# Routed attention: score and maximum products through one ring of three PSUM bank pairs, one maximum pass for two heads

### Which function is being tuned?

```python
def gqa(x, wq, wk, wv, wo, n_kv):
    q = (x @ wq).reshape(B, S, N_HEADS, D_K).transpose(0, 2, 1, 3)      # 8 heads of 16
    k = (x @ wk).reshape(B, S, n_kv, D_K).transpose(0, 2, 1, 3)
    v = (x @ wv).reshape(B, S, n_kv, D_K).transpose(0, 2, 1, 3)
    k = jnp.repeat(k, groups, axis=1)
    v = jnp.repeat(v, groups, axis=1)
    scores = jnp.einsum('bhqd,bhkd->bhqk', q, k) / jnp.sqrt(jnp.float32(D_K))
    attn = jax.nn.softmax(scores, axis=-1)
    out = jnp.einsum('bhqk,bhkd->bhqd', attn, v)
    return out.transpose(0, 2, 1, 3).reshape(B, S, D_MODEL) @ wo
...
sel = jnp.argmax(jax.nn.softmax(relu(x.mean(axis=1) @ r_w1 + r_b1) @ r_w2 + r_b2, axis=-1), axis=-1)
h = h + gqa(layernorm(h), *params[sel], n_kv)
```

### What was edited?

Scores and maxima share one ordered list and one ring of three bank pairs (banks 0 to 5); bank 6 collects the values products and bank 7 alone serves the other steps. A maximum step is now for two heads: two products into two banks and one reduce over both. The queries are kept once, with both heads' rows; the two products of a pair read rows 0 to 63 and 64 to 113 of queries and keys. Shifts and query builds are one DVE instruction each where they were two, the values of the tokens pass through bank 7, and the shift of a stage stands at its last slots. The zeroing of the query copies is gone.

```diff
+def maxima(stage):
+    p, c = stage // NC, stage % NC
+    return [("max", g * NT + t, part) for g in (2 * p, 2 * p + 1) for t in range(3 * c, 3 * c + 3) for part in range(NC)]
+def shift(stage, n):
+    return [("shift", 2 * (stage // NC) + n, stage % NC)] if stage < STAGES2 else []
+def slot_items(m):
+    stages = [maxima(stage) for stage in range(STAGES2)] + [[], []]
+    items = []
+    if m < 0:
+        for k, item in enumerate(stages[0]):
+            items += [item] + ([("v", k // 6, 0)] if k % 6 == 5 else [])
+        ahead = stages[1][:AHEAD]
+        return items + ahead[:2] + shift(0, 0) + ahead[2:3] + shift(0, 1) + ahead[3:]
+    stage, r = m // NT, m % NT
+    if m < QUADS:
+        own = stages[stage + 1][AHEAD + 2 * r:AHEAD + 2 * r + 2] if r < 7 else stages[stage + 2][2 * r - 14:2 * r - 12]
+        items += [("score", 2 * m, 0)] + own[:1] + [("score", 2 * m + 1, 0)]
+        items += (shift(stage + 1, 1) if r == 8 else []) + own[1:]
+    if 1 <= m <= QUADS:
+        items += [("values", m - 1, 0)]
+    items += shift(stage + 1, 0) if r == 7 else []
+    items += [("sum", n, 0) for n in range(STAGES2) if m == min(NT * (n + 1) + 2, QUADS + 1)]
+    items += [("norm", n, 0) for n in range(STAGES2) if m == min(NT * (n + 1) + 3, QUADS + 1)]
+    return items + [("out", c, 0) for c in range(NC) if m == min(NT * (NC + c + 1) + 4, QUADS + 1)]
...
+PLAN = [item for m in range(-1, QUADS + 2) for item in slot_items(m)]
+PAIRED = [item for item in PLAN if item[0] in ("max", "score")]
+RING = [item for item in PLAN if item[0] not in ("max", "score", "values")]
...
+def paired_before(k, kind):
+    return sum(item[0] == kind for item in PAIRED[:k])
+def pair_banks(*item):
+    return 2 * (PAIRED.index(item) % 3)
...
-        q_even, o = place("q_even", o, [T, 4, SP], FR)
-        q_odd = nc.alloc_sbuf_tensor_at("q_odd", [T, 4, SP], FR, offset=nc.lookup_mloc(rings).addr)
-        q_head = (q_even, q_odd)
+        q4, o = place("q4", o, [128, 4, SP], FR)
         head_rows = (slice(0, 64), slice(64, T))
         k4, o = place("k4", o, [128, 4, SP], FR)
...
-                            nc.scalar.activation(p2[0:kk, n % 4, :, :], banks(2 * (n % 2), 2, kk, CH),
+                            nc.scalar.activation(p2[0:kk, n % 4, :, :], banks(pair_banks("score", n, 0), 2, kk, CH),
                                                  ACT.Exp).then_inc(p3_ready, 1)
...
-                    for dst, rows in zip(q_head, head_rows) if kind == "q" else [(k4, slice(0, T))]:
-                        last = nc.vector.scalar_tensor_tensor(
-                            dst[rows, g, part], qk_high[rows, "qk".index(kind), part].bitcast(FP32), sign[rows, :],
-                            ps[rows, i % BUILD_BANKS * BANK:i % BUILD_BANKS * BANK + CH], ALU.mult, ALU.add)
-                    last.then_inc(build_read, 1)
-                for r, item in enumerate(RING):
-                    ring_step(r, *item[1:])
-                    if item[1:] == ("shift", 0, 0):
-                        routed_values()
+                    nc.vector.scalar_tensor_tensor(
+                        (q4 if kind == "q" else k4)[0:T, g, part], qk_high[0:T, "qk".index(kind), part].bitcast(FP32),
+                        sign[0:T, :], ps[0:T, i % BUILD_BANKS * BANK:i % BUILD_BANKS * BANK + CH],
+                        ALU.mult, ALU.add).then_inc(build_read, 1)
+                for item in PLAN:
+                    if item[0] == "max":
+                        pair_max(*item[1:])
+                    elif item in RING:
+                        ring_step(*item)
+                    if item == ("shift", 3, 0):
...
+            def pair_max(u, part):
+                k = paired_before(PAIRED.index(("max", u, part)), "max")
+                width = min(CH, SEQ - CH * part)
+                dve.wait_ge(max_ps, k + 1)
+                nc.vector.tensor_reduce(third_max[:, 2 * u:2 * u + 2, part],
+                                        banks(pair_banks("max", u, part), 2, T, width), axis=AX, op=ALU.max,
+                                        negate=True).then_inc(max_read, 1)
+                g, t = u // NT, u % NT
+                if (g % 2, t % 3, part) == (1, 2, NC - 1):
+                    dve.wait_ge(max_read, k + 1)
+                    stage_max(g // 2 * NC + t // 3)
+            def ring_step(kind, n, c):
+                r = RING.index((kind, n, c))
                 dve.wait_ge(ring_ps, r + 1)
-                bank = ps[:, (5 + r % 3) * BANK:(6 + r % 3) * BANK]
-                if kind == "max":
-                    width = min(CH, SEQ - CH * c)
-                    last = nc.vector.tensor_reduce(third_max[:, n, c:c + 1], bank[0:T, 0:width], axis=AX, op=ALU.max,
-                                                   negate=True)
-                    last.then_inc(ring_read, 1)
-                    g, t, j = n // (2 * NT), n // 2 % NT, n % 2
-                    if (g % 2, t % 3, j, c) == (1, 2, 1, NC - 1):
-                        dve.wait_ge(ring_read, r + 1)
-                        stage_max(g // 2 * NC + t // 3)
+                bank = ps[:, 7 * BANK:8 * BANK]
+                if kind == "v":
+                    dve.wait_ge(pads_zero, 1)
+                    nc.vector.tensor_copy(v2[:, 3 * n:3 * n + 3, :, 0:K1],
+                                          bank[0:T, 0:3 * D].rearrange("p (t h c) -> p t h c", t=3, h=H1)
+                                          ).then_inc(ring_read, 1)
                 elif kind == "shift":
                     part = slice(CH * c, CH * (c + 1))
-                    for q, rows in zip(q_head, head_rows):
-                        last = nc.vector.tensor_tensor(q[rows, n, part], bank[rows, 0:CH],
-                                                       q[rows, n, part].bitcast(FP32), ALU.add)
-                    last.then_inc(ring_read, 1)
+                    nc.vector.tensor_tensor(q4[0:T, n, part], bank[0:T, 0:CH], q4[0:T, n, part].bitcast(FP32),
+                                            ALU.add).then_inc(ring_read, 1)
...
-                    last = mm(ps[32 * j:32 * j + 32, 4 * BANK:4 * BANK + CH],
+                    last = mm(ps[32 * j:32 * j + 32, 6 * BANK:6 * BANK + CH],
...
+            def pair_free(k):
+                if k >= 3 and PAIRED[k - 3][0] == "max":
+                    pe_.wait_ge(max_read, paired_before(k - 2, "max"))
+                elif k >= 3:
+                    pe_.wait_ge(p3_ready, paired_before(k - 2, "score"))
+            def pair_max(u, part):
+                pair_free(PAIRED.index(("max", u, part)))
+                g, t, first = u // NT, u % NT, pair_banks("max", u, part)
+                for j, rows in enumerate(head_rows):
+                    at = (first + j) * BANK
+                    last = mm(ps[0:T, at:at + CH], q4[rows, g, T * t:T * (t + 1)], k4[rows, g, CH * part:CH * (part + 1)])
+                last.then_inc(max_ps, 1)
+            def pair_scores(n):
+                gc, kt = n // 2 // NT, n // 2 % NT
+                g, c, first = 2 * (gc // NC) + n % 2, gc % NC, pair_banks("score", n, 0)
+                kk = LAST if kt == NT - 1 else T
+                pair_free(PAIRED.index(("score", n, 0)))
+                pe_.wait_ge(ring_read, through_ring("shift", g, c))
+                for j, rows in enumerate(head_rows):
+                    at = (first + j) * BANK
+                    last = mm(ps[0:kk, at:at + CH], k4[rows, g, T * kt:T * kt + kk], q4[rows, g, CH * c:CH * (c + 1)])
+                last.then_inc(s3_ps, 1)
+            def ring_item(kind, n, c):
+                r = RING.index((kind, n, c))
+                if r >= 1:
+                    pe_.wait_ge(ring_read, r)
+                bank = ps[:, 7 * BANK:8 * BANK]
+                if kind == "v":
+                    for i in range(3):
+                        t = 3 * n + i
+                        last = mm(bank[0:T, D * i:D * (i + 1)], xnT[:, T * t:T * (t + 1)], w_sel[:, 2 * D:3 * D])
...
             def routed_attention():
-                for m in range(QUADS + 2):
-                    thirds = in_thirds(items_at(m), m < QUADS)
-                    if m < QUADS:
-                        gc, kt = m // NT, m % NT
-                        c = gc % NC
-                        pe_.wait_ge(ring_read, through_ring("shift", 2 * (gc // NC) + 1, c))
-                        kk = LAST if kt == NT - 1 else T
-                        for n in (2 * m, 2 * m + 1):
-                            if n >= 2:
-                                pe_.wait_ge(p3_ready, n - 1)
-                            for j in range(2):
-                                g = 2 * (gc // NC) + n % 2
-                                at = (2 * (n % 2) + j) * BANK
-                                last = mm(ps[0:kk, at:at + CH], k4[0:T, g, T * kt:T * kt + kk],
-                                          q_head[j][:, g, CH * c:CH * (c + 1)])
-                            last.then_inc(s3_ps, 1)
-                            for r in thirds[n - 2 * m]:
```

(53 more changed lines are left out.)

### What does the profiler show before the change?

How to read it: one execution, slowest core, us unless ns; L and a number is a source line. 1 busy time by engine, 2 the same in 40 slices (tenths; PEclk the granted TensorE clock), 3 DMA queues, 4 the chain that set the end, 5 groups by cost and what they waited for, 6 DMA issues and landing times. The chain is left out here.

```text
span 1121.8 us, 17218 instructions; the slowest of 8 cores (1117.0 to 1121.8 us)
## 1 busy us (share of the span) xinstructions
PE 949.5 (85%) x5316; PEld 705.1 (63%) x5316; DVE 826.2 (74%) x3498; ACT 699.0 (62%) x1106; POOL 202.8 (18%) x296
## 2 busy tenths in 40 slices
PE   2689999999989999998989889884666377999986
PEld 1568887878767777776767667652445234555554
DVE  0455555667996889978998998768996578777751
ACT  0278888789978888888878876832223140554453
POOL 0000000002323224223333332332561000000000
PEclk9889999999999999999999998996778577888888
DMA  4332111111121121111111111000000100000000
GB/s 103 87 87 65 39 26 26 26 43 34 37 66 45 45 63 27 26 26 26 27 26 26 27 25 26 1 1 1 1 1 10 19 1 0 1 1 1 1 7 13
DMA packets 40697, 31.23 MB, mean 28 GB/s; under 512 B 16579, under 2 KB 40222, under 8 KB 40606
## 3 DMA queue, kind: packets, MB, share of 16 engines
q1 hardware_dynamic: 39302, 29.02, 11.5%
q10 hardware_dynamic: 1304, 1.11, 0.4%
HBM read 4.36 MB, written 0.52 MB: 4 GB/s over the span
## 5 line engine op out<-in xcount | busy, mean ns | idle before, releaser
L1635 PE MATMUL ps<-pt_whole,v_all 114*128 114x342 f32 x864 | 277.0, 457 | 0.0
L1635 PEld LDWEIGHTS ps<-pt_whole,v_all 114*128 114x128 f32 x864 | 160.8, 193 | 66.7 <-issue 3.3
L1292 DVE CUSTOM_DVE_ANT_0 rings<-rings 114x1025 f32<-114x1025 f32 x144 | 183.0, 1271 | 5.0
L782 ACT ACTIVATE rings<-ps 114x1026 f32<-114x1026 f32 (+1 forms) x146 | 149.8, 1026 | 54.8 <-PE ps L1635 29.0
L782 ACT ACTIVATE pt_whole<-ps 114x1026 f32<-114x1026 f32 x144 | 148.1, 1028 | 49.9 <-PE ps L1883 47.3
L922 ACT ACTIVATE rings<-rings,rowmax 114x1025 f32<-114x1025 f32 x144 | 166.1, 1154 | 18.1 <-DVE rowmax L1292 17.9
L1883 PEld LDWEIGHTS ps<-ident,rings 114*114 114x114 f32 x1296 | 137.2, 135 | 37.2 <-issue 21.7
L1883 PE MATMUL ps<-ident,rings 114*114 114x114 f32 x1296 | 150.2, 261 | 0.0
L1021 ACT ACTIVATE big<-ps 114x684 f32<-114x684 f32 (+1 forms) x108 | 75.5, 739 | 101.4 <-PE ps L1635 100.1
L1289 DVE TENSOR_SCALAR rings<-rings 114x1025 f32<-114x1025 f32 x144 | 102.4, 711 | 43.8 <-ACT rings L782 29.2
L1573 DVE TENSOR_REDUCE stage<-ps 114x1 f32<-114x342 f32 (+1 forms) x216 | 99.0, 507 | 34.3 <-PE ps L1635 34.1
(11 more groups left out here) (272 smaller groups left out, 1517.4 us busy)
## 6 DMA issues: line engine op xcount, KB each, us to landing
q_high<-pair_high SPq DMA_DIRECT2D x96, 85.5 KB, 2.1
q_rest<-pair_rest SPq DMA_DIRECT2D x96, 85.5 KB, 2.2
k_all<-pair_high SPq DMA_DIRECT2D x48, 85.5 KB, 2.1
k_all<-pair_rest SPq DMA_DIRECT2D x48, 85.5 KB, 2.2
base<-in_position_table SPq DMA_DIRECT2D x1, 513.0 KB
w_vo<-in_L_attn_Wv ACTq DMA_DIRECT2D x1, 512.0 KB
w_o<-in_L_attn_Wo ACTq DMA_DIRECT2D x1, 512.0 KB
routes<-in_L_ffn_W_q SPq DMA_DIRECT2D x2, 256.0 KB
```

Of the source, the lines that this page charges most:

```text
L782: return nc.scalar.activation(dst, src, ACT.Copy)
L1292: nc.vector.tensor_tensor_reduce(out=mring[:, s % 3, 0:SEQ], in0=ring[:, s % 2, 0:SEQ], in1=mring[:, s % 3, 0:SEQ], scale=-1.0 / math.sqrt ...
L1635: return nc.tensor.matmul(out_, lhsT, rhs, start=start, stop=stop)
```

### How long did it take before?

| | us |
|---|---|
| measured time, median | 1123.96 |
| profiled execution: its own time | 1123.63 |
| span of its slowest core (core 4) | 1121.8 |
| PE busy over the span | 949.5 |
| DVE busy | 826.2 |
| ACT busy | 699.0 |
| maximum passes (L1573): 216, first and last start | 928.2, 1081.7 |
| DVE busy in 910:920 / 930:940 (builds / opening) | 9.09 / 8.99 |
| PE busy in 910:920 / 930:940 | 9.24 / 9.29 |

### What was predicted before the run?

It saw no engine full in the last stage from about 910 us, and latency of the bank pairs as what is left; 4 + 4 + 11 + 3 = 22 us saved, less 2 for the clock, gave 1104 us, range 1091 to 1118.

### What happened to the run time?

New time over old: 1.0087, so slower.

The kernel takes 1132.0 to 1136.3 us where it took 1123.3 to 1125.0 us: a ratio of 1.0087, 95% interval 1.0061 to 1.0113. (The plain median of the runs after, 1165.88 us, holds two executions of 1195.5 and 1225.5 us in which cores of one die ran at a lower clock than those of the other; such executions are left out of every time and ratio given here.) The profiled execution took 1132.01 us, with a span of 1130.2 us on core 6.

A forecast was written before the change was run, and what follows sets the result against it.

The forecast's parts named there:

- less 2 us for a clock that falls more often as PE does less: Last stage: 2 us taken off the summed gain because the clock falls more often when PE has less work.
- the forecast 22 us: Whole change: gains of 4 + 4 + 11 + 3 us, before 2 us are taken off for the clock.
- strongest way to the other side: Most of last stage: half clock, PE still waiting on the pair ring; slot 2.7 not 2.4 us, about 1132 us; slower 0.08.
- The slot at full clock: Main loop: a slot falls from about 2.35 us to 2.1 us, latency being what is left.
- The hold of a bank pair: Main loop: a pair is held about 1.4 us, 0.8 of reading and an estimated 0.6 of fill and handshakes.
- 4/3 of a hold: Main loop: four pairs used per slot, three exist, so 4/3 x 1.4 = 1.9 us, 2.1 with the values products.
- The 2.67 us read at a clock of 0.83: Old last stage: 31 DVE passes in 20 us, about 7.5 slots, so 2.67 us a slot.
- the forecast 11 us for 45 slots: Main loop: 45 slots, each 0.25 us shorter, save 11 us.
- 3 us for the last nine and the shifts: Single shift passes and the last nine slots, which get three pairs for two, save 3 us.
- 4 us for the builds: Builds: dropping the queries' second write, 6.9 us of DVE, saves 4 us, as PE and ACT are close behind.
- 4 us for the opening: Opening: 18 pairs save 18 x 0.15 = 2.7 us plus some handshakes, say 4 us.
- one pass over two banks: Maximum passes: one DVE pass over two banks should take 0.86 us where two take 1.01.

### Why was the prediction wrong?

It forecast 1104 us (1091 to 1118) and a faster kernel; the kernel became 0.87% slower.

**The main cause.** The two half-height products of a pair ran side by side: put into the kernel before, both of a pair started at 1001.17 us and were 0.63 and 0.62 us long. They took half the time of two that run one behind the other: at a clock of 0.50, 0.28 us from one pair's start to the next instead of 0.57. In the kernel after, the granted clock was 0.50 from the end of the builds until 1090 us, nearly the whole main loop, where the kernel before had a mean of 0.90 (960 to 1080 us). With half-height products alone put into the kernel before, and nothing else changed, the clock was 0.50 in nearly all of the loop and the time 1158.6 to 1160.1 us instead of 1123.0 to 1125.7. With everything of the change kept but full-height products (which mix the two heads, so that kernel serves for times only), the clock was 1.00 and the time 1099.9 us; with the half-height products merely issued twice, 1.00 and 1101.6 to 1103.0 us. At half clock the values products are slower too: they hold PE for 1.29 us of a slot (1007.75 to 1009.04), where they hold it for 0.71 at full clock (1011.03 to 1011.74, products issued twice). That is 0.58 us a slot in work that the change left alone, or 5.2 us in a stage of nine slots. From the first exponential of the second stage to that of the third were 33.1 us with the products issued once and 25.3 us issued twice, so the values make 5.2 of these 7.8 us. The main loop with the products issued once took 175.1 us, and issued twice 141.2 us.

With each pair issued once and side by side the clock was 0.50 in nearly all of the main loop in both rings; in the two kernels with the new ring whose pairs stream for longer it was 1.00. That the shorter streaming cost the clock rests on these runs; by what rule the clock is granted none of them shows.

**The step that failed: "less 2 us for a clock that falls more often as PE does less".** The direction was right and the size was not. Between the products issued once and issued twice in the main loop lie 32.0 us (1132.8 us with the products issued twice in the opening alone, 1100.8 with them issued twice in the loop alone, one run each). Without that loss the other gains would have come to about the forecast 22 us: the two kernels that kept the clock were 21 to 24 us faster than the kernel before. The prediction's strongest way to the other side was a half clock through most of the stage, priced at 1132 us; measured were 1132.0 to 1136.3. It was given a chance of 0.08. The kernel before already lost its clock in this stage (0.83 over 20 us), and the change halves the time of most of its products, so this rival deserved the larger chance. That its price came true is in part luck: it had a slot go from 2.4 to 2.7 us, while over the 54 slots of the main loop the mean was 2.85 us before and 3.24 after. Both were too low by about 0.5 us, and only their difference counts.

**The slot at full clock, forecast at 2.1 us after 2.35.** This failed too. The hold of a bank pair was right (forecast 1.4 us, of which 0.6 had no row behind it; measured, in the kernel with products issued twice, from the score's start at 1011.74 until PE goes on at 1013.15, 1.41 us). But 4/3 of a hold, for four steps that share three pairs, assumed that the pairs turn freely. The order is fixed: the fourth step of a slot needs the pair that the first took, and the values products stand behind the fourth. So a slot is one hold, one product step and the values: 1.41 + 0.50 + 0.71 = 2.62 us, which is what the trace shows. At half clock the same sum is 1.47 + 0.56 + 1.29 = 3.32 us. The old slot, in its turn, was 2.0 to 2.2 us in steady running at full clock. The 2.35 us came from 17 maximum passes in a 10 us window, taken as four to a slot; but four of a stage's 36 passes stood at the change of stage, and the same window has ten exponentials, two to a slot, which gives 2.0 us. The 2.67 us read at a clock of 0.83 counted 31 passes, of which 24 are maxima, in a window that holds a change of stage. In steady running at full clock, then, the new ring with products issued twice is slower a slot than the old one.

**Why the ring is nevertheless worth 21 to 24 us when the clock holds.** With full-height products the main loop takes 138.1 us against 153.9 before, in spite of the longer slot. Up to the first exponential of the last stage it took 123.0 us instead of 133.4, and from there to the last exponential 15.1 instead of 20.5: 10.4 and 5.4 us, close to the forecast 11 us for 45 slots and 3 us for the last nine and the shifts. But the first of them came by another way than the one forecast, which is luck: not from shorter slots, but from the changes of stage. From the first exponential of a stage's last slot to the first of the next stage, before and with full-height products in the new ring:

```profile
997.50 0.74 ACT L1021 ACTIVATE big<-ps 113x684 f32<-113x684 f32 x1 [0.78 <-PE ps L1635]
...
1004.63 1.59 ACT L1021 ACTIVATE big<-ps 114x684 f32<-114x684 f32 x2 [5.12 <-PE ps L1635]
```

```profile
990.95 1.37 ACT L1031 ACTIVATE big<-ps 113x684 f32<-113x684 f32 x2 [1.49 <-PE ps L1644]
993.55 1.37 ACT L1031 ACTIVATE big<-ps 114x684 f32<-114x684 f32 x2 [1.23 <-PE ps L1644]
```

That is 7.13 us and 2.60 us. The kernel before stood still for its shifted queries at changes of stage (14.2 us of PE waits in all for those writes, 4.6 of them ahead of the first score) and ran at half clock behind such waits (0.50 from 1004 to 1009, 1032 to 1036, 1059 to 1063 and 1086 to 1098 us); the new order makes the shifts earlier, between the steps of the running stage. How much of the 15.8 us is the waits and how much the clock was not separated.

**Builds, opening and shifts.** The forecast of 4 us for the builds and 4 us for the opening came out at 4.8 and 4.9 us, and one pass over two banks takes 868 ns, forecast 860. Of the opening's 4.9 us, though, only 1.2 lie in its maximum passes (16.5 us before, 15.3 after, by the starts of the step behind them), where 2.7 and handshakes were forecast. The other 3.7 us lie between the passes and the first exponential. There, the old kernel did 2.8 us of other vector work (copies of the values, 1.49 us, and routed weights, 1.35 us) between the two shifts, while PE waited:

```profile
952.31 0.63 PE L1635 MATMUL ps<-q_even,k 114*114 114x342 f32 x1 [4.57 <-DVE q_odd L1583]
```

In the new kernel nothing of that work stands between them. How the 3.7 us divide between this and the single writes was not separated.

### What carries over to other kernels?

Before PE is given less to do, look at the granted clock of the stretch and at the PE work that stays: here the halved products came with a clock of 0.50, at which the untouched values products took 1.29 us of a slot instead of 0.71, and the kernel became 0.9% slower. Where a stretch already dips below full clock (here 0.83 over 20 us), try the scheduling change and the array packing as two changes; here the first alone took 1099.9 us, in a kernel that mixes the heads, and both together 1132 or more. Issuing the side-by-side products twice, which keeps the heads apart, gave back most of the difference: 1101.6 to 1103.0 us. For a ring in fixed order, write down the cycle that closes on itself (hold of one buffer, the step that waits for it, and what stands behind that step), not the average of holds over buffers.

### What did the runs show of the hardware?

Within 960 to 1080 us, in windows of 10 us up to 1000 us and of 20 us behind it, PE counted as busy for 92 to 97% of the time at 0.50 (the change as it stands) and for 90 to 99% at 1.00 (full-height products): in these two runs the busy share did not tell which clock was granted. Issuing each product a second time, 864 instructions more, took about 30 us off the time (1132.0 to 1136.3 us against 1101.6 to 1103.0). Side-by-side scores alone did not keep the clock down: in the kernel after, in 1100 to 1110 us, where scores are still issued once but no maximum products stand between them, it was 1.00. And a clock lost ahead of the loop was no harm in the one run that shows it: with the products issued twice from the first score on it was 0.50 in 930 to 940 us, 1.00 in 950 to 960, and the kernel took 1100.8 us.
